# Second attention of a two-layer model: X of its first batches is loaded after the first blocks of the last expert's rows instead of after all five

## What was changed

The five X loads of the second attention cover other batches and no longer wait together. Load i waits for the scatter-add of block XBLOCKS[i] of the last expert (and of the three before it): batch 0 for block 0, batch 1 for block 1, batches 2 and 3 for block 3, the other twelve for block 4. A batch of 112 tokens fills at most 112 rows of an expert, so these blocks hold all of its rows. The first two loads go ahead of the contexts that were issued before them. GpSimd computes the first batch's root (`pool_roots(e, 1)`) ahead of the scatter-add of block 4. The conversions of weight chunks 38 and 39 go back to their usual places between blocks on ScalarE; VectorE's for chunk 38 too, and GpSimd's for chunk 39 moves into the attention's step 4. The exponential is written in place (NS2), PP2 is gone, and the minima wait for the transposes of the batch two before. MN2, SM2 and RC2 move out of the area shared with XG.

```diff
-XLOADS = ((0, 2), (2, 4), (4, 8), (8, 12), (12, B))
+XLOADS = ((0, 1), (1, 2), (2, 4), (4, 10), (10, B))
+XBLOCKS = (0, 1, 3, 4, 4)
...
-        PP2 = sb("PP2", [S, 2, KEYS], at=Cx)
...
-                    t = e.transpose(ps[0:KC, 2 + b % 2, c * S:(c + 1) * S], PP2[:, b % 2, c * KC:(c + 1) * KC], ident[0:S, 0:S])
+                    t = e.transpose(ps[0:KC, 2 + b % 2, c * S:(c + 1) * S], NS2[:, b % 2, c * KC:(c + 1) * KC], ident[0:S, 0:S])
...
                     n = base + per * ex + 10 + c
-                    if c < per - 2 and n < NCHUNK and not last:
+                    if c < per - 2 and n < NCHUNK:
                         act_weights_hi(e, n)
-                for c in range(per - 2 if last else 0):
-                    act_weights_hi(e, base + per * ex + 10 + c)
...
             def exps(b):
                 e.wait_ge(min3, b + 1)
-                if b >= 2:
-                    e.wait_ge(pt3, b - 1)
                 if b >= 4:
                     e.wait_ge(rc3, b - 3)
-                e.activation(PP2[:, b % 2, :], NS2[:, b % 2, :], ACT.Exp, bias=MN2[:, b % 4:b % 4 + 1], scale=-1.0,
+                e.activation(NS2[:, b % 2, :], NS2[:, b % 2, :], ACT.Exp, bias=MN2[:, b % 4:b % 4 + 1], scale=-1.0,
...
             def mins(b):
                 e.wait_ge(sc3, b + 1)
                 if b >= 2:
-                    e.wait_ge(exp3, b - 1)
+                    e.wait_ge(pt3, b - 1)
...
                 last = layer == 0 and ex == E - 1
                 for c in range(5):
+                    if last and c == 4:
+                        between()
                     rows_added(ex, c)
                     if c < per - 2 and not last:
                         lo(base + per * ex + 10 + c)
-                for c in range(per - 2 if last else 0):
-                    lo(base + per * ex + 10 + c)
...
-            for t in range(1, B + 5):
-                roots(t)
+            for t in range(first, B + 5):
+                pool_roots(e, t)
+                if t == 4:
+                    pool_weights_lo(e, 4 * E + 7)
...
             def kept(i):
+
                 b0, b1 = XLOADS[i]
+                last = 5 * (E - 1) + XBLOCKS[i]
+                for n in range(last + 1 - NY, last + 1):
+                    e.wait_ge(*row_done(0, n))
                 e.dma_start(X[:, b0:b1, :], x_d.ap()[b0 * S:b1 * S, :].rearrange("(b s) d -> s b d", s=S)).then_inc(d_xl[i], 16)
...
+            kept(0)
+            kept(1)
             e.wait_ge(y_mm[0], 5 * E)
             context_n(0)
             context_t(e, 2)
+            kept(2)
             context_n(1)
             context_t(e, 3)
-            for n in range(5 * E - 1 - NY, 5 * E):
-                e.wait_ge(*row_done(0, n))
-            for i in range(3):
-                kept(i)
+            kept(3)
             context_n(2)
-            kept(3)
+            kept(4)
             context_n(3)
-            kept(4)
...
             pool_attention0(e)
-            pool_experts(e, 0)
-            pool_attention1(e)
+            pool_experts(e, 0, lambda: pool_roots(e, 1))
+            pool_attention1(e, 2)
```

More of the change, by code:

```diff
@@ L116, in build_kernel @@
         toki = sb("toki", [S, B], I32)
+        MN2, SM2, RC2 = (sb(n, [S, 4]) for n in ("MN2", "SM2", "RC2"))
         ident = cst[:, C_ID:C_ID + 128]
@@ L179, in build_kernel @@
         NS2 = sb("NS2", [S, 2, KEYS], at=Cx)
-        MN2 = sb("MN2", [S, 4], at=Cx)
-        SM2 = sb("SM2", [S, 4], at=Cx)
-        RC2 = sb("RC2", [S, 4], at=Cx)
-        PP2 = sb("PP2", [S, 2, KEYS], at=Cx)
         PT2 = sb("PT2", [KC, 2, 3 * S], at=Cx)
-        sb("past_XG", [128, 10 * RW - 2 * 2 * S - 4 * KEYS - 12 - 6 * S], at=Cx)
+        sb("past_XG", [128, 10 * RW - 2 * 2 * S - 2 * KEYS - 6 * S], at=Cx)
         CT2 = sb("CT2", [128, 4, 2, KEYS], at=Cx)
@@ L928, in act_experts @@
                             act_weights_hi(e, n)
-                last = layer == 0 and ex == E - 1
                 for c in range(5):
@@ L1457, in dve_experts @@
                     rows_done(ex, c)
-                    if c < per - 2 and not last:
+                    if c < per - 2:
                         lo(base + per * ex + 10 + c)
-                for c in range(per - 2 if last else 0):
-                    lo(base + per * ex + 10 + c)
                 if between and ex == E - 2:
@@ L1714, in pool_experts, with pool_roots, pool_attention1 @@
                         lo(base + per * ex + 10 + c)
-                for c in range(per - 2 if last else 0):
-                    lo(base + per * ex + 10 + c)
-                if between and ex == E - 2:
+                if between and not last and ex == E - 2 and layer == 1:
                     between()
[L1720 to L1736, removed]
+        def pool_roots(e, t):
+            new, old = t - 1 < B, t - 5 >= 0
+            if new:
+                e.wait_ge(var3, t)
+            if old:
+                e.wait_ge(var4, t - 4)
+            i = (t - 1) % 2
+            cols = slice(4 + i if new else 6 + i, 7 + i if old else 5 + i, 2)
+            if t > 2:
+                e.wait_ge(rs34, t - 2)
+            e.tensor_scalar(rs[:, cols], st2[:, cols, 1], EPS, None, ALU.add).then_inc(eps, 1)
+            Chain.eps += 1
+            e.wait_ge(eps, Chain.eps)
+            half = epsm[:, 1:2].broadcast_to([S, 2]) if new and old else epsm[:, 1:2]
+            e.tensor_tensor(rs[:, cols], rs[:, cols], half, ALU.pow).then_inc(rs34, 1)
+        def pool_attention1(e, first):
             sent = 0
-            for t in range(1, B + 5):
-                roots(t)
+            for t in range(first, B + 5):
+                pool_roots(e, t)
+                if t == 4:
+                    pool_weights_lo(e, 4 * E + 7)
                 for b0, nb in CHUNKS1:
```

## The computation

```python
x = x + attention16(layernorm(x), ctx)          # 16 heads
x = x + moe_top2(layernorm(x), w1, b1, w2, b2)  # 8 experts, at most 560 rows each, segment_sum of rows
# second attention: one head, over the same context, no projections
e = jnp.einsum('bid,bjd->bij', layernorm(x), ctx) / 16 - (1 - mask) * NEG_BIG
x = x + jnp.einsum('bij,bjd->bid', softmax(e), ctx)
x = x + sparse_mixer_ffn(layernorm(x), gate_w, v1, v2, v3)
# x (16, 112, 256), ctx (16, 375, 256), float32
```

## The kernel as it stood

| | us |
|---|---|
| median of 3 runs | 1037.29 (1036.89 to 1039.52) |
| profiled execution, its own time | 1036.47 |
| span of the profile | 1034.5 |
| TensorE matmul busy | 913.1 (88%) |
| VectorE busy | 695.0 (67%) |
| GpSimd busy | 470.1 (45%) |
| ScalarE busy | 437.5 (42%) |
| mean granted TensorE clock | 0.933 of full speed |

### One profiled run, no edit

How to read it: one execution, slowest core, us unless ns; L and a number is a source line. 1 busy time by engine, 2 the same in 40 slices (tenths; PEclk the granted TensorE clock), 3 DMA queues, 4 the chain that set the end, 5 groups by cost and what they waited for, 6 DMA issues and landing times.

```text
span 1034.5 us, 22198 instructions
## 1 busy us (share of the span) xinstructions
PE 913.1 (88%) x7911; PEld 845.3 (82%) x7911; DVE 695.0 (67%) x1982; ACT 437.5 (42%) x922; POOL 470.1 (45%) x440
## 2 busy tenths in 40 slices
PE   4759999899999839999999759864999999999997
PEld 4559889789888728999999737644999999999886
DVE  7537668477768547777777538865677788777443
ACT  3235555365555425555564424412423333333220
POOL 4122232541621345777676623653346455545514
PEclk9679999899999959999999979956999999999998
DMA  7878888877975156878877576636244345334101
GB/s 194 165 182 223 227 202 223 231 176 202 229 163 120 30 149 215 193 181 216 216 198 182 119 189 193 196 106 243 72 123 118 95 114 147 104 94 122 22 4 24
DMA packets 111824, 160.42 MB, mean 155 GB/s; under 512 B 12624, under 2 KB 100016, under 8 KB 109776
## 3 DMA queue, kind: packets, MB, share of 16 engines
q1 hardware_dynamic: 97760, 140.40, 50.6%
q0 software_dynamic: 13936, 18.33, 8.9%
HBM read 103.45 MB, written 56.96 MB: 155 GB/s over the span
## 4 chain that ended last, share of the span: by engine, by line
PE 49%; DVE 6%; DMA 3%; issue 3%; POOL 2%; ACT 1%; POOLq 0%; SPq 0%; DVEq 0%
PE ps L351 42%; PE ps L562 2%; DVE HTH L1421 2%; DMA x_scratch<-XG 1%; PE ps L650 1%; DMA XG<-xg_scratch 1%; POOL xg_scratch L1625 1%; PE ps L667 1%; PE ps L718 1%; DVE XN L1228 1%; DMA X<-x_scratch 1%; DMA xg_scratch<-XN,dest 1%; DVE r_sel L1020 1%; PE ps L365 1%; PE ps L370 0%
## 5 line engine op out<-in xcount | busy, mean ns | idle before, releaser
L351 PE MATMUL ps<-XGH,WH 128*128 128x280 f32 (+1 forms) x768 | 220.1, 287 | 3.2 <-DVE GT L1417 2.2
L351 PE MATMUL ps<-XGL,WH 128*128 128x280 f32 (+1 forms) x768 | 221.6, 289 | 0.0
L351 PE MATMUL ps<-XGH,WL 128*128 128x280 f32 (+1 forms) x768 | 221.2, 288 | 0.0
L1681 POOL TENSOR_TENSOR HTL<-GT,HTH 128x280 fp32r<-128x280 f32 x112 | 115.1, 1031 | 163.3 <-DVE HTH L1421 163.3
L1275 DVE CUSTOM_DVE_ANT_0 NS<-ps,negm 112x375 f32<-112x375 f32 x256 | 135.6, 541 | 51.9 <-PE ps L457 51.6
L351 PE MATMUL ps<-WH,HTH 128*128 128x256 f32 (+1 forms) x536 | 153.0, 285 | 2.5 <-POOL HTL L1681 2.5
L351 PEld LDWEIGHTS ps<-XGH,WH 128*128 128x128 f32 x768 | 147.8, 193 | 4.2 <-DVE GT L1417 2.8
L351 PE MATMUL ps<-WL,HTH 128*128 128x256 f32 (+1 forms) x536 | 150.6, 281 | 0.0
L351 PE MATMUL ps<-WH,HTL 128*128 128x256 f32 (+1 forms) x536 | 150.3, 280 | 0.0
L351 PEld LDWEIGHTS ps<-XGH,WL 128*128 128x128 f32 x768 | 147.9, 193 | 0.0
L351 PEld LDWEIGHTS ps<-XGL,WH 128*128 128x128 f32 x768 | 147.4, 192 | 0.0
(11 more groups left out here) (224 smaller groups left out, 1946.9 us busy)
## 6 DMA issues: line engine op xcount, KB each, us to landing
WG<-in_v SPq DMA_DIRECT2D x48, 512.0 KB, 3.8
KST<-k_scratch SPq DMA_DIRECT2D x48, 376.0 KB, 5.5
WG<-in_w SPq DMA_DIRECT2D x32, 512.0 KB, 5.1
k_scratch<-KHL SPq DMA_DIRECT2D x64, 188.0 KB
CT<-in_ctx_t SPq DMA_DIRECT2D x32, 375.0 KB, 5.4
xg_scratch<-zero SPq DMA_DIRECT2D x8, 1289.8 KB, 9.8
xg_scratch<-zero SPq DMA_DIRECT2D x16, 586.2 KB, 6.9
XG<-xg_scratch SPq DMA_DIRECT2D x14, 536.0 KB, 3.7
```

The source lines that it names most:

```text
L351: m = e.matmul(out_ap, l, r, start=n == 0, stop=n == len(steps) - 1)
L1681: e.tensor_tensor(HTL[:, f, cols], GT[:, gi % NG, :], HTH[:, f, cols], ALU.subtract).then_inc(hl_pool[layer], 1)
```

## Measured

Change in run time: +0.44%.

The changed kernel takes 1043.14 us (median of 18 runs, 1039.08 to 1045.15), the kernel before 1037.59 us (18 runs, 1035.79 to 1041.52) beside it. The ratio is 1.0044, 95% interval 1.0032 to 1.0057: slower by 3.3 to 5.9 us (5.5 us between the medians, 4.6 us by the ratio), where 6.3 us faster had been forecast.

What follows compares the result with a forecast made beforehand. The prediction took a chain, not an engine, to bound the kernel. X asked for 9.4 us earlier, less some 2.2 us lost to transfers, leaves 7.2; for worse load overlap it took 6.3 off: 1031.0 us, range 1027.5 to 1035.0.

Steps and rivals of the forecast that it cites:

- batch 0's X asked for 9.4 us earlier: Start of the second attention: batch 0 waits for block 0 alone, landing at 588.4, so its X is requested 9.4 us earlier.
- an earlier start gained in full if data keeps up: Second attention, 620 to 640 us: TensorE is busy 19.86 of 20 us, so an earlier start is gained in full.
- Block 4 was to be held up to 601.4 us: GpSimd issues block 4 after batch 0's statistics and root, so it lands near 601.4 instead of 597.8.
- The transfers ahead of batch 4's scores: Behind block 4, X of twelve batches and three contexts take 13.5 us at 188 GB/s, losing some 2.2 us of gain.
- TensorE's lower clock after the gap: TensorE after its idle gap: the lower clock (0.87) is shared by both kernels.
- The moved conversion: GpSimd's moved weight half in the attention: stays off the path, costing at most its 2.82 us in slack.
- The strongest other side: Batch 4 starts no earlier because X and contexts land late, plus 3.6 us for later block 4: 1040.9 us; slower: 0.05.

## Review

### Why the prediction was wrong

The main cause of the loss: the load of X of batches 2 and 3, which waits for block 3's add, stands in the sync engine's queue ahead of two contexts, and X of batches 4 to 15 and two more contexts come behind them. In the changed kernel's trace nothing is issued from 598.9 to 605.6 us, and from 601.5 to 612.5 us 1.88 MB moved, where the kernel before moved 2.32 MB in the same 11 us. The transposed context of batch 4 then lands at 621.3 us, counted from the same experts' end, instead of 618.5. TensorE, some 6 us ahead by then, stands still for 5.46 us ahead of batch 4's scores, and its clock is at 1.2 GHz from 627.0 to 637.2 us: the scores take 2.81 us instead of 1.43. Batch 4's scores still begin 0.6 us earlier than before (621.3 against 621.9); by batch 5 the kernel is 3.3 us behind, and that is at the slow clock. With 1.38 MB of X left out of both kernels the difference of 5.5 us between them became -0.5 us. With the two contexts put ahead of the waiting load the gap was 0.25 us and the kernel took 1039.85 us. With the old loads and the old place of the first root, and all else of the change, it took 1037.69 us against 1037.50. The 3.3 us are of one pair of traces; what of the 5.5 us between the medians is beyond them wasn't traced.

- The prediction had batch 0's X asked for 9.4 us earlier, and an earlier start gained in full if data keeps up. The first half held and more. Block 0's add landed in 4.05 us instead of the assumed 5.43, the one batch loaded in 2.24 us instead of 5.30, and X of batch 0 was there 13.8 us earlier. The step that failed is the second half. The minima of batch 0 stand in VectorE's program behind the statistics of batch 2, so TensorE and ScalarE waited for batch 2's X, and the minima came only 7.7 us earlier.
- The change lets batches 2 and 3 wait for block 3 alone, and the prediction gave this no term. Block 3 was no earlier than block 4 even in the trace of before. Its add, issued 1.9 us ahead, landed at 597.60 and that of block 4 at 597.79; in the changed kernel, issued 2.7 us ahead, it landed at 605.51 and block 4 at 606.49. The contexts' loads were under way beside both. X of batch 2 came 2.8 us earlier, no more.
- Block 4 was to be held up to 601.4 us. Counted from the same experts' end it landed at 599.0 us, 1.2 us later than before instead of 3.6. This term was too large, and the loss isn't there.
- The transfers ahead of batch 4's scores were put at 2.53 MB, 13.5 us at 188 GB/s, with 2.2 us of the gain lost by them. This is the term that was mis-sized. It was counted from block 4 and left out what the queue held back ahead of it: X of batches 2 and 3, natural context 1 and transposed context 3, 1.0 MB. From 605.59 to 628.76 us these 3.53 MB took 23.2 us, 152 GB/s; other transfers moved another 0.7 MB beside them, 181 GB/s in all. The full term is 9.7 us larger.
- TensorE's lower clock after the gap was to be shared by both kernels. That was wrong. Before, there was one stretch at 0.50, 17.1 us long and over at 609.0 us. The changed kernel has three, 23.9 us together, and the last, of 10.2 us, comes with the gap at batch 4.
- The moved conversion was to stay off the path, and did: beside it one VectorE instruction took 2.43 us instead of 0.41, which nothing waited for.
- TensorE is busy 19.86 of 20 us from 620 to 640 in the kernel before, so an earlier start was to be gained in full, if data keeps up. The condition didn't hold. 12 MB of contexts go through this stage, which moves some 190 GB/s in all. With the X loads left out batches 4 to 12 were 5.6 us earlier and batch 13 was 0.4 us earlier, because the natural contexts of batches 11 to 13 came no sooner (that of batch 13 at 670.3 us, counted from the same experts' end, against 670.5). A busy engine in the middle of a stage doesn't show what ends the stage.
- The strongest other side was 1040.9 us: X and contexts so late that batch 4 starts no earlier, plus 3.6 us for a later block 4. The first half came about (0.6 us earlier), and its chance was too low. The 3.6 us did not: block 4 was 1.2 us later, and the loss behind batch 4 is the clock's. That 1040.9 lies nearer the measured 1043.14 than the forecast does is in part luck.

The Trainium skill says in "TensorE: Matmul & The Clock Gate", in the section on clock oscillation, that a wait for a transfer between bursts of matmuls lets the clock fall and that the next burst starts cold. The trace agrees: TensorE idle from 623.39 to 628.85 us, the clock at 0.50 from 627.0 to 637.2. "DMA: Bandwidth & Descriptors" of the Trainium skill, in the section on queues, rings and completion order, says that all DMAs of the sync engine share one row of rings and that each ring is consumed in order. The trace agrees in this: of the loads of the changed kernel X of batches 4 to 9 landed at 616.9 us, X of batches 10 to 15 at 623.2 and the transposed context of batch 4 at 628.8, in the order of their issue.

### What to carry to other kernels

Before a load is let go earlier, write down everything behind it in the same queue and give each item the time at which it is first used. A load that waits holds up all of them; here the item that had 3.4 us of slack set the price. And when a stage streams its operands, ask whether bytes or the start end it: an early start is worth only what its last transfers can follow.

### What the runs showed of the hardware

- Scatter-adds beside loads: with the contexts' loads under way the add of block 3 took 7.1 us from the start of its issue to its landing (7.5 us in the changed kernel), and with only the ends of earlier loads beside it the add of block 0 took 4.05 us. A block whose add was issued 1.9 us ahead of another's landed with it.
- A small load is quick while the queue is empty: 0.11 MB landed 2.24 us after its issue. In the full queue a transposed context of 0.38 MB took 12.7 us, and the sync engine needed up to 5.03 us to issue one load. The same context, issued into the kernel before with 1.38 MB of X left out, took 3.1 us.
- A gap of 5.46 us on TensorE took that much of a lead of 6 us, and work at 1.2 GHz behind it took 3.9 us more within one batch: at the gap's end the kernel was still 0.6 us ahead of the one before, one batch later 3.3 us behind.
- VectorE's normed rows of one batch took 2.43 us instead of 0.41 while GpSimd converted a weight chunk (2.35 us), in the changed kernel's trace and in that with the two contexts first.
